# A bilinear gather on GpSimd: each row's gathers wait until the row before has landed

## The chip, the cores and the metric

The kernel runs on one core of one Trainium2 chip. The core has five engines that run beside each other and meet at semaphores: TensorE (PE in the profile), VectorE (DVE), ScalarE (ACT), GpSimd (POOL) and SyncE (SP, which issues most of the DMAs). Sixteen DMA engines move the data. The metric is the device time of one execution in microseconds (us), from the first instruction to the end; smaller is better.

## The reference, cut to what matters

Four layers are applied to an image batch of 4 x 128 x 128 x 64 numbers (32-bit floats). Each takes the group norm of the running sum and adds its result to it:

```
x = x + conv3x3(gn(x))                 # then a 64 x 64 product
x = x + deformable_conv(gn(x))         # the layer of this change
x = x + focal_modulation(gn(x))        # depthwise 3x3, 5x5, 7x7, gates, norm
x = x + triangle(gn(x))                # row-by-row products of two operands, norm, gate
```

The second layer predicts, for every pixel, for each of 2 channel groups and 9 taps, an offset in x and y. It reads the group-normed image at that place by bilinear interpolation, that is four neighbours weighted and summed, and then convolves the sampled values:

```
loc = clip(grid + tap + offsets)                       # (B, H, W, 9, 2) for each group
out = wa*gather(y0,x0) + wb*gather(y1,x0) + wc*gather(y0,x1) + wd*gather(y1,x1)
s   = depthwise3x3(out) -> pointwise                   # 288 channels -> 32, for each group
```

Where to read is known only when the offsets have been computed. So the samples are fetched by indirect DMAs, whose addresses come from a table of indices.

## The kernel before, in words

For every image a table is written to memory whose entries hold, for each group and pixel, a pair of neighbouring values; an indirect DMA reads 512 bytes for each of the 128 pixels of an image row, which is all four neighbours of 32 channels. One image row needs 2 groups x 9 taps = 18 such DMAs (`GK`), each 64 KB. There are 4 x 128 = 512 image rows and so 9216 gathers.

Work goes in steps of four rows (`ROWS`), 32 steps to an image (`PER`), 128 in all. Each of the four rows `r` has its own buffer `gat[r]`, its own slice `idx[:, r, :]` of the indices and its own semaphore `landed[r]`. A gather adds 16 to that semaphore when its data has arrived, so after step `n` the count of row `r` is `16 * GK * (n + 1)`.

GpSimd's part is the function `step` at line 536, run in a hardware loop (line 549) for each image. For row `v = 4n + r` it waits until VectorE has given the indices (`idx_given`, line 539) and has finished with the buffer's last contents (`summed`), counts the row (`started`, line 541) and issues 18 gathers (line 543). Then it goes on to the next row. Both awaited counts run ahead by four rows at the start. GpSimd's queue is in order, so whatever waits in it holds up all that stands behind.

VectorE's part is `row` (line 1668). It waits for `landed[r]`, copies the indices of the same `r` of the next step into `idx` (line 1656), multiplies the gathered values by the bilinear weights (line 1678), and adds up the four neighbours (line 1685), which releases the buffer. Once per step it also computes the next step's indices and weights (lines 1634 to 1652). TensorE turns the sums (lines 1294 and 1298), ScalarE copies them out (lines 1008 and 1012), and TensorE does the convolution as matmuls (line 1307).

Beside the rows, the other layers of the neighbouring images are woven into the same loops by `drive`, `shares` and `weave`: a table of stages says which layer's part runs in which steps, and each engine's part of it stands at fixed places between the parts of the rows. `AHEAD` stages prepare images that come later, `BEHIND` stages finish the image before. One of the latter is the depthwise stage, 8 steps for each of three images: TensorE multiplies by banded matrices (line 1163), which SP loads in pieces of 768, 1280 and 1792 KB (line 668) as soon as TensorE has done with the last. After the last image's rows its own `BEHIND` stages run alone, with no gathers.

Of the kernel before, what the change touches and what calls it, by code (L numbers as in the profile page):

```python
# [41 lines left out]
GK = G * K9  # L42
# [148 lines left out]
def build(nc, x, mats, vecs, conv_kt, conv_w, off_w, dw_w, pw_w, dw_b, gate_w, base_loc, base_idx, taps,  # L191
          out):
    ctx = ExitStack()
    with ctx:
# [6 lines left out]
        def sems(*names):  # L201
            return tuple(ctx.enter_context(nc.semaphore(n)) for n in names)
# [150 lines left out]
        with nc.Block() as block:  # L353
            @block.sync
            def _(sp):
                for dst, src in ((kt, conv_kt), (w0, conv_w), (mat[:], mats), (vec[:], vecs), (pw, pw_w), (dwb, dw_b),
                                 (dw, dw_w), (offw[:], off_w), (gw[:], gate_w), (base0[:], base_loc),
                                 (gbase[:], base_idx)):
                    sp.dma_start(dst, src).then_inc(loaded, 16)
                sp.wait_ge(loaded, 16 * N_LOAD)  # L360
# [72 lines left out]
        landed = sems(*(f"landed{r}" for r in range(ROWS)))  # L433
# [75 lines left out]
        with nc.Block() as block:  # L509

            @block.gpsimd
            def _(pool):

                def shift_upper(t):
                    nc.gpsimd.tensor_scalar(xn[C:P, 4 * t + 1:4 * t + 5, 1:W + 1],
                                            xb[C:P, t * TILE:(t + 1) * TILE].rearrange("p (h w) -> p h w", w=W),
                                            gn[C:P, 0:1], gn[C:P, 1:2], ALU.mult, ALU.add).then_inc(upper, 1)

                pool.wait_ge(gn_done, 1)
                pool.wait_ge(padded, 1)  # L520
                for t in range(TB):
                    shift_upper(t)
                pool.wait_ge(upper, TB)
                for m in range(MCH):
                    for dy in range(3):
                        for dx in range(3):
                            nc.gpsimd.tensor_scalar(wk[:, m, dx, (3 - dy) * C:(4 - dy) * C], pw[:, m, 0:C],
                                                    dw[:, m, 3 * dy + dx:3 * dy + dx + 1], None, ALU.mult)\
                                .then_inc(wk_ready, 1)
                pool.wait_ge(wk_ready, N_ZERO + MCH * K9)  # L530
                pool.wait_ge(gn_done, 2)
                for t in range(TB):
                    shift_upper(t)
                pool.wait_ge(upper, 2 * TB)

                def step(n, b):
                    for r in range(ROWS):
                        v = n * ROWS + r
                        pool.wait_ge(idx_given, v + 1)  # L539
                        pool.wait_ge(summed, v + 1)  # L540
                        pool.sem_inc(started, 1)  # L541
                        for k in range(GK):
                            nc.gpsimd.indirect_dma_start(  # L543
                                gat[r][:, k % K9 * G + k // K9, :], None, table[b].rearrange("(n e) -> n e", e=PAIR),
                                bass.IndirectOffsetOnAxis(ap=idx[:, r, k:k + 1], axis=0))\
                                .then_inc(landed[r], 16)

                for b in range(NB):
                    with pool.Fori(b * PER, (b + 1) * PER) as n:  # L549
                        step(n, b)  # L550
# [1300 lines left out]
```

## Time and profile before

| | |
|---|---|
| three timed runs | 12348.97, 12353.93, 12355.17 us; median 12353.93 |
| the profiled execution's own time | 12354.69 us |
| its span, first to last instruction | 12352.9 us |
| busy in the span: PE, DVE, ACT, POOL | 63%, 42%, 14%, 71% |
| gathers (line 543) | 9216, 8736.2 us busy, 948 ns each in the mean |
| queue of the gathers | 604.57 MB, 19.3% of the 16 DMA engines' time |
| queue of SP's transfers | 596.71 MB, 14.8% |

How to read it: "busy" is the share of the span in which an engine worked on an instruction; register, branch and semaphore instructions don't count, nor does the issuing of DMAs. For GpSimd, whose gathers are written out by the engine, they do count. A name such as "gathered<-table,idx" says what an instruction writes and reads, "L543" is line 543 of the kernel. Idle time before an instruction is put down to what ended it. A "q" behind an engine's name (POOLq) is its sequencer, which reads the program, waits at semaphores and hands instructions to the engine.

### The profile page before, as it was taken

To read this page: it belongs to the slowest core of one execution; us is meant where nothing else is said; L and a number is where in the kernel's file an instruction comes from. 1 tells how busy PE (TensorE), PEld (TensorE's weight loads), DVE (VectorE), ACT (ScalarE), POOL (GpSimd) and SP (SyncE) were. 2 spreads that over 40 slices of the span, in tenths; PEclk is the share of its full clock that TensorE was granted. 3 is DMA by queue.
4 is the path that set the end of the run, shared out by engine and by line. 5 is a ranking of instruction groups with operands and counts; after the bars stand their busy time and mean duration, and the time that the engine had idled before them with its cause. 6 is when DMAs were issued, how large, how long until landed. Compare 5 with 4: busy or idle time off the path is not lost.

```text
span 12352.9 us, 102336 instructions
## 1 busy us (share of the span) xinstructions
PE 7780.7 (63%) x30934; PEld 5504.5 (45%) x30934; DVE 5157.2 (42%) x5993; ACT 1778.5 (14%) x2822; POOL 8786.8 (71%) x9300
## 2 busy tenths in 40 slices
PE   5676667666467765554457765655456775655488
PEld 3444434444346643433336643443335653343374
DVE  3444443434344443343344444344344444344333
ACT  1011111110011112110011111210001111211015
POOL 4777777777777777777777777777777777777700
PEclk8787778777678877776678887776678887877699
DMA  2333333333244423432234422332234432343271
GB/s 93 101 90 101 109 87 108 108 94 99 74 124 156 136 64 82 112 93 61 70 100 150 151 81 69 105 102 74 56 81 145 154 111 61 92 116 91 57 249 56
DMA packets 878204, 1254.74 MB, mean 102 GB/s; under 512 B 183385, under 2 KB 663065, under 8 KB 859993
## 3 DMA queue, kind: packets, MB, share of 16 engines
q0 software_dynamic: 294912, 604.57, 19.3%
q1 hardware_dynamic: 511784, 596.71, 14.8%
q10 hardware_dynamic: 71344, 51.39, 1.3%
q8 instruction: 89, 1.46, 0.0%
q14 instruction: 75, 0.61, 0.0%
HBM read 1069.42 MB, written 245.43 MB: 106 GB/s over the span
## 4 chain that ended last, share of the span: by engine, by line
POOL 69%; issue 23%; PE 4%; DVE 1%; DMA 0%; POOLq 0%; ACT 0%; DVEq 0%; SPq 0%; ACTq 0%; PEldq 0%
POOL gathered L543 69%; PE stage L1163 2%; PE stage L1035 1%; PE acc L1035 0%; DMA gathered<-table,idx 0%; DVE srow L1685 0%; PE pt L1035 0%; DVE gathered L1678 0%; POOLq L541 0%; PE wtb L1035 0%; PE acc L1307 0%; POOLq L549 0%; POOLq L539 0%; ACT room L911 0%; ACT room L915 0%
## 5 line engine op out<-in xcount | busy, mean ns | idle before, releaser
L543 POOL DMA_INDIRECT gathered<-table,idx x9216 | 8736.2, 948 | 2841.7 <-issue 2805.2
L1307 PE MATMUL acc<-stt,room 128*128 128x256 f32 (+2 forms) x15360 | 4216.9, 430 | 314.2 <-ACT stt L1008 314.2
L1307 PEld LDWEIGHTS acc<-stt,room 128*128 128x128 f32 (+1 forms) x15360 | 3194.5, 217 | 1254.5 <-issue 413.0
L1294 PE MATMUL pt<-mat,srow 128*128 128x128 f32 x2048 | 526.0, 406 | 3656.2 <-DVE srow L1685 3656.2
L1656 DVE COPY idx<-idxn 128x18 uint32<-128x18 uint32 x512 | 97.9, 191 | 5221.8 <-DMA gathered<-table,idx 5209.8
L1294 PEld LDWEIGHTS pt<-mat,srow 128*128 128x128 f32 x2048 | 339.6, 202 | 3924.1 <-DVE srow L1685 3912.7
L1685 DVE TENSOR_REDUCE srow<-gathered 128x576 f32<-128x2304 f32 x512 | 2075.8, 4054 | 1.8
L1008 ACT ACTIVATE stt<-pt 128x1024 f32<-128x1024 f32 (+1 forms) x512 | 415.9, 812 | 6932.8 <-PE pt L1294 6929.3
L1678 DVE TENSOR_TENSOR gathered<-gathered,wtb 128x2304 f32<-128x2304 f32 x512 | 1305.7, 2550 | 63.1 <-DMA gathered<-table,idx 62.7
L1035 PE MATMUL stage<-room,mat 128*128 128x512 f32 (+1 forms) x1360 | 820.0, 737 | 284.1 <-DVE room L1600 81.4
L1163 PEld LDWEIGHTS stage<-room 128*128 128x128 f32 x6784 | 831.6, 205 | 33.7 <-issue 32.1
L1163 PE MATMUL stage<-room 128*128 128x128 f32 x6784 | 832.4, 288 | 14.6 <-DMA room<-toep 11.4
L1035 PEld LDWEIGHTS stage<-room,mat 128*128 128x128 f32 x1360 | 310.9, 253 | 627.4 <-issue 337.6
L1102 PE MATMUL stage<-room,offw 128*72 (+1 forms) x768 | 382.8, 652 | 50.2 <-PEq L483 36.7
L1081 PE MATMUL stage<-room,cw 128*128 (+1 forms) x768 | 358.9, 623 | 40.0 <-PEq L483 36.9
L1012 ACT ACTIVATE stt<-pt 64x256 f32<-64x256 f32 (+1 forms) x512 | 166.7, 326 | 1495.8 <-PE pt L1298 1494.5
L1634 DVE TENSOR_TENSOR loc<-off,base 128x144 f32<-128x144 f32 x128 | 39.4, 308 | 754.1 <-DMA off<-offs 743.4
L1081 PEld LDWEIGHTS stage<-room,cw 128*128 128x128 f32 x768 | 150.8, 202 | 227.2 <-issue 226.6
L1102 PEld LDWEIGHTS stage<-room,offw 128*72 128x72 f32 x768 | 116.1, 159 | 274.4 <-issue 263.5
L1035 PE MATMUL stage<-room,scaled 128*128 x336 | 204.9, 709 | 15.6 <-SPq L483 6.9
L895 ACT ACTIVATE room<-stage 128x512 f32<-128x512 f32 x192 | 115.3, 601 | 680.0 <-PE stage L1163 679.7
L1298 PE MATMUL pt<-mat,srow 128*64 128x128 f32 x512 | 186.5, 364 | 1.1 <-ACT stt L1008 1.1
(212 smaller groups left out, 4158.2 us busy)
## 6 DMA issues: line engine op xcount, KB each, us to landing
gathered<-table,idx POOLq DMA_INDIRECT x9216
room<-toep SPq DMA_DIRECT2D x48, 1792.0 KB
room<-toep SPq DMA_DIRECT2D x64, 1280.0 KB, 6.0
room<-toep SPq DMA_DIRECT2D x64, 768.0 KB, 6.3
table<-room SPq DMA_DIRECT2D x64, 512.0 KB, 2.9
toep<-in_taps SPq DMA_DIRECT2D x128, 224.0 KB, 3.6
gathered<-toep SPq DMA_DIRECT2D x16, 1792.0 KB
toep<-in_taps SPq DMA_DIRECT2D x128, 160.0 KB, 3.2
```

What stands on the lines that cost most here:

```text
L543: nc.gpsimd.indirect_dma_start(gat[r][:, k % K9 * G + k // K9, :], None, table[b].rearrange("(n e) -> n e", e=PAIR), bass.IndirectOffsetOn ...
L1008: nc.scalar.activation(stt[:, SLOT_OF[r], 0:4, 1:W + 1], over_slots(r, pt[:]), ACT.Copy)\
L1012: nc.scalar.activation(stt[0:C, SLOT_OF[r], 4, 1:W + 1], over_slots(r, pt[0:C, 0, :]), ACT.Copy)\
L1035: return nc.tensor.matmul(dst, w, r, start=True, stop=True)
L1081: ins = nc.tensor.matmul(PB[u][:], cw0[:, 2 * k:2 * k + 2, :].rearrange("p a c -> p (a c)"), window(k // 3, k % 3, t), start=(k == 0), sto ...
L1102: ins = nc.tensor.matmul(PB[0][0:2 * NOFF, :], offw[:, k, :], window(k // 3, k % 3, t), start=(k == 0), stop=(k == 5))
L1163: ins = nc.tensor.matmul(PB[2 * u + l % 2][:, c * W:(c + 1) * W], band(b, l, u)[:, c * k + dx, :], cin[l][u][:, c, at:at + W], start=(dx = ...
L1294: ins = nc.tensor.transpose(pt[:, m, :], srow[r % 2][:, m * P:(m + 1) * P], M["ident"])
L1298: nc.tensor.transpose(pt[0:C, 0, :], srow[r % 2][:, (MCH - 1) * P:KC], M["ident"])\
L1307: ins = nc.tensor.matmul(sums_of[:, pairs, :], wk[0:kk, m, dx, at:at + P], stt[0:kk, slots, m, dx:dx + W], start=start and m == 0 and dx == 0,
L1678: tt(g4, g4, wb, ALU.mult).then_inc(weighted, 1)
L1685: nc.vector.tensor_reduce(srow[r % 2][:].rearrange("p (s c) -> p s c", c=CG), gat[r][:].rearrange("p s (q c) -> p s c q", q=4), AX.X, ALU. ...
```

## The change

One line is added at the end of each row in GpSimd's loop. After it has issued the row's 18 gathers, GpSimd waits until the count of that row's semaphore says that all 18 have landed, and only then begins the next row. Nothing else is changed: the buffers, the indices, the order of the gathers and all other engines' programs are as they were.

```diff
                         for k in range(GK):
                             nc.gpsimd.indirect_dma_start(
                                 gat[r][:, k % K9 * G + k // K9, :], None, table[b].rearrange("(n e) -> n e", e=PAIR),
                                 bass.IndirectOffsetOnAxis(ap=idx[:, r, k:k + 1], axis=0))\
                                 .then_inc(landed[r], 16)
+                        pool.wait_ge(landed[r], 16 * GK * (n + 1))
```

## Rows read from the trace of the kernel before

**Rows 1.** The page: busy time (share) xinstructions of each engine; the ending chain's shares.

```profile
PE 7780.7 (63%) x30934; PEld 5504.5 (45%) x30934; DVE 5157.2 (42%) x5993; ACT 1778.5 (14%) x2822; POOL 8786.8 (71%) x9300
...
POOL 69%; issue 23%; PE 4%; DVE 1%; DMA 0%; POOLq 0%; ACT 0%; DVEq 0%; SPq 0%; ACTq 0%; PEldq 0%
```

**Rows 2.** Line 543 alone: min/median/max ns, first and last start; idle before it until.

```profile
L543 POOL DMA_INDIRECT gathered<-table,idx x9216: 940/944/1462, 180.7 to 11723.9; - x197
...
  issue: 2805.2, 9206
```

**Rows 3.** Timeline where gathers begin: start, us, engine, line, operation [idle before <-releaser].

```profile
179.57 0.18 DVE L1656 COPY idx<-idxn 128x18 uint32<-128x18 uint32 x1 [3.16 <-ACTq L483]
...
180.74 1.16 POOL L543 DMA_INDIRECT gathered<-table,idx  x1 [33.76 <-DVE idx L1656]
...
182.20 0.94 POOL L543 DMA_INDIRECT gathered<-table,idx  x1 [0.30 <-issue]
```

**Rows 4.** GpSimd's sequencer by line: min/median/max ns, first and last start us.

```profile
L541 POOLq EVENT_SEMAPHORE  x512: 42/43/43, 179.8 to 11687.5; - x171
...
L509 POOLq DRAIN  x1: 20778/20778/20778, 11710.0 to 11710.0; - x1
```

**Rows 5.** The chain in order of time, where GpSimd's loop goes round: start, us, what.

```profile
6021.40 0.03 POOLq L549
...
6021.84 0.04 POOLq L541
```

**Rows 6.** Timeline of a quiet stretch: a row's 18th gather, and VectorE's copy.

```profile
6012.92 0.94 POOL L543 DMA_INDIRECT gathered<-table,idx  x1 [0.30 <-issue]
...
6015.48 0.18 DVE L1656 COPY idx<-idxn 128x18 uint32<-128x18 uint32 x1 [15.27 <-DMA gathered<-table,idx]
```

**Rows 7.** Timeline at the last gather of all, and VectorE's first work on it.

```profile
11723.88 0.94 POOL L543 DMA_INDIRECT gathered<-table,idx  x1 [0.30 <-issue]
...
11726.43 2.55 DVE L1678 TENSOR_TENSOR gathered<-gathered,wtb 128x2304 f32<-128x2304 f32 x1 [15.86 <-DMA gathered<-table,idx]
```

**Rows 8.** Timeline of a depthwise step: landings, SP's band loads, 18th gathers.

```profile
3808.08 0.18 DVE L1656 COPY idx<-idxn 128x18 uint32<-128x18 uint32 x1 [4.19 <-DMA gathered<-table,idx]
...
3824.06 3.03 SPq L668 DMA_DIRECT2D room<-toep  x2
...
3825.13 0.94 POOL L543 DMA_INDIRECT gathered<-table,idx  x1 [0.30 <-issue]
...
3830.15 0.17 DVE L1656 COPY idx<-idxn 128x18 uint32<-128x18 uint32 x1 [15.17 <-DMA gathered<-table,idx]
...
3846.96 4.81 SPq L668 DMA_DIRECT2D room<-toep  x2
...
3847.88 0.94 POOL L543 DMA_INDIRECT gathered<-table,idx  x1 [0.30 <-issue]
...
3854.78 0.28 DVE L1656 COPY idx<-idxn 128x18 uint32<-128x18 uint32 x1 [16.04 <-DMA gathered<-table,idx]
```

**Rows 9.** Busy us by engine in stretches of that step; last: PEclk, DMA share, GB/s.

```profile
3829.00:3832.00 3.00, 2.96 (x13) 1.98 (x11) 1.85 (x2) 0.00 (x0) 2.39 (x3) 1.00 1.02 399
3832.00:3835.00 3.00, 0.00 (x0) 0.00 (x0) 2.96 (x3) 0.00 (x0) 2.20 (x3) 1.00 0.52 176
...
3858.00:3861.00 3.00, 0.00 (x0) 0.00 (x0) 2.86 (x5) 0.00 (x0) 2.39 (x3) 0.75 0.75 281
```

**Rows 10.** Timeline: first and last of 66 late rows in depthwise stretches, 18th gather and copy.

```profile
3574.07 0.94 POOL L543 DMA_INDIRECT gathered<-table,idx  x1 [0.30 <-issue]
...
3579.79 0.22 DVE L1656 COPY idx<-idxn 128x18 uint32<-128x18 uint32 x1 [14.87 <-DMA gathered<-table,idx]
...
9991.62 0.95 POOL L543 DMA_INDIRECT gathered<-table,idx  x1 [0.30 <-issue]
...
9998.45 0.36 DVE L1656 COPY idx<-idxn 128x18 uint32<-128x18 uint32 x1 [15.46 <-DMA gathered<-table,idx]
```

**Rows 11.** The chain in order of time: a landing among the late ones elsewhere.

```profile
561.86 8.33 DMA gathered<-table,idx
```

## The prediction

> **What bounds the kernel now.** I read the page first: GpSimd (POOL) is busy 71% of the span, more than any other engine, and the chain that ended last runs through its gather line for 69% and through "issue" for 23% [rows 1]. "Issue" is time in which nothing that the profile shows was awaited, so the next question is whose it is. The gather line taken by itself answers it: 9216 indirect DMAs, median 944 ns each, from 180.7 to 11723.9 us, and before 9206 of them the engine sat idle for "issue", 2805.2 us in all, 0.30 us each time [rows 2]. So GpSimd writes gathers without a pause from the first to the last, one per (11723.9 - 180.7) / 9215 = 1.253 us, a row of 18 in 22.5 us, and it waits for nobody. VectorE, TensorE and ScalarE follow it; VectorE sat idle 15.27 us before a row's data came in [rows 6]. After the last gather, 12352.9 - 11724.8 = 628 us are left that this change does not touch.
>
> The second thing to see is that GpSimd's sequencer runs far ahead of the engine. Its final drain begins at 11710.0 and lasts 20.8 us [rows 4], while the last gather starts only at 11723.88 [rows 7]: 13.9 / 1.25 = 11 gathers stood queued. The semaphore work at a row's boundary is therefore done long before the engine gets there, and the boundary costs nothing beyond the ordinary 0.30 us.
>
> **What the change does to a boundary.** It adds one wait after each row's 18th gather. Queued behind the wait are the row counter, the next row's two waits and the next 18 gathers, so the sequencer can no longer run ahead: when the row has landed, the queue in front of the engine is empty and has to be filled again. Nobody else gains a wait of his own, but everybody waits for the later gathers. The wait removes no work and no bytes. Those next two waits are met long before: the first four rows of indices are given at the start, and after that row v + 4 gets its indices when row v lands. I take them at nothing; if VectorE came too late with them, it would have to be late by three rows.
>
> *Landing.* The trace does not show GpSimd awaiting a landing, but VectorE does it on the same semaphore, and while it idles its index copy begins with the landing. In a quiet stretch the 18th gather starts at 6012.92 and the copy at 6015.48: 2.56 us [rows 6]. In the very last row, with no gather behind it, it is 11726.43 - 11723.88 = 2.55 us [rows 7]. I take 2.55, which is 2.55 - 0.94 = 1.61 us after the gather has left the engine.
>
> *Restart.* The only time the engine starts gathers from an empty queue is the beginning: the index copy that released it ends at 179.57 + 0.18 = 179.75, the gather starts at 180.74, 0.99 us later [rows 3]. A boundary adds the sequencer's arithmetic. At every fourth that is the loop's end, from 6021.40 to the end of the semaphore step at 6021.88, 0.48 us [rows 5], of which the step's 0.04 is already inside the 0.99; at the others I count one arithmetic step, 0.03 us like the first of the loop's [rows 5]. Averaged, (3 x 0.03 + 0.44) / 4 = 0.13. Restart: 0.99 + 0.13 = 1.12. From below, it can't well be under the 0.30 us that stands between two gathers with the queue full [rows 2]; from above, that first gather also took 1.16 us where others take 0.94 [rows 3], 0.22 more if every first of a row does so. I keep 1.12, since it is the same operation in the same situation.
>
> Per quiet boundary: 1.61 + 1.12 - 0.30 = 2.43 us. There are 511 of them (the wait after row 512 has nothing behind it): 2.43 x 511 = 1242 us.
>
> *Late rows.* Not all rows are quiet. Counted over the trace, 402 of 512 land within 2.8 us, 110 later. Of these, 66 lie in the three stretches in which the depthwise stage of an earlier image runs beside the rows (the first lands after 3579.79 - 3574.07 = 5.72 us, the last after 6.83 [rows 10]; mean 5.73, so 3.2 over a quiet one), and 44 elsewhere with a mean of 1.5 over (the worst like the 8.33 us at 561.86 [rows 11]). As they stand they would add 66 x 3.2 + 44 x 1.5 = 277 us. The depthwise ones will move, though. SP's band loads follow the landing of the row before by 16 to 17 us (3824.06 after 3808.08, 3846.96 after 3830.15 [rows 8]) and then fill the DMA engines (share 1.02 [rows 9]). Now the 18th gather starts 17.0 and 17.7 us after that landing, at the head of the burst (3825.13, 3847.88 [rows 8]). Afterwards it starts 1.12 + 17 x 1.25 = 22.4 us after it. The shorter burst, whose engines are half idle again in 3832 to 3835, ends near 3833.5, 25.4 us after the landing: 3 us of it are left, and with some 0.5 us for the gathers held up (an estimate) the row lands after 3.5 us instead of 5.02. The longer one, still at 0.75 in 3858 to 3861 [rows 9], ends near 3860.3, 30.1 us after: 7.7 + 0.5 = 8.2 us instead of 6.90. The third load of a step moves less than either and I count it as the shorter. Mean 5.07, 2.5 over a quiet one: 66 x 2.5 = 166. The other 44 I leave at 66.
>
> **Sum.** 1242 + 166 + 66 = 1474 us. The profiled execution took 12354.7 us (span 12352.9), 0.8 above the median of the three timed runs, so nothing is taken off: 12354.7 + 1474 = 13829, forecast 13830 us, 12% slower.
>
> Where the page differs: the Trainium skill, DMA: Bandwidth & Descriptors, "Anatomy of one DMA", gives a GpSimd DMA 2.0 us plus bytes over 436 GB/s, for one of these (64 KB) an estimate of 2.15 us, mostly the receipt of the last write. This trace shows 2.55 from the engine's start; by the page's figure the sum would be 0.40 x 511 = 204 us smaller.
>
> **Rivals.**
> *The restart is cheap.* If the sequencer holds the next row's first gather decoded behind the wait, only the ordinary 0.30 us is left: 0.82 x 511 = 419 us less, 13410. For it: 0.99 was measured once, on the first gather of the program. Against it: that engine had then stood for 33.8 us with its instructions waiting, as well prepared as it could be. Chance 0.13.
> *Restart and landing cost more.* Each row's first gather takes 1.16 us as the first one did (0.22 x 511 = 112 us), and no depthwise row gains from the shift (45 us more): 13986. Chance 0.12.
> *Not slower after all.* The 0.30 us between gathers could be the price of the full queue: the sequencer blocked, and handing over only when a place falls free. With the queue never full it would vanish, 17 x 0.30 = 5.1 us per row against the 2.43 + 0.45 paid: 2.22 x 511 = 1134 us better than before, 11220. It decides the sign once the pause falls under 0.30 - 2.88 / 17 = 0.13 us. Against it: after the first gather, with almost nothing queued, the second already follows at 0.30 [rows 3]. Nor do gathers land sooner once fewer are under way: the last row, with nothing behind it, took 2.55 like the others [rows 7]. (The Trainium skill, same page, "Latency and other measured facts", speaks for sooner, with a smaller fixed cost under lighter memory load; the trace does not show it.) Chance 0.02.
> *The wait does not bite,* since the semaphore counts from the program's start and its value might be reached early. The target is the count through this very row, so the row's own 18th gather must have landed. 12354. Chance 0.02.
>
> **How the numbers follow.** Forecast 0.71, the rivals 0.13, 0.12, 0.02 and 0.02. The forecast's own range is 13640 to 13930: depthwise excess gone (-166) or as now (+45), and the restart 0.1 off either way (51). With the two rivals of its side, in part, 8 times in 10 the time lies in 13420 to 14050. What a measurement of this kernel can tell from no change is 0.2%, 25 us. Slower by more than that 0.96, within it 0.02, faster 0.02.
>
> **What would show it.** In the changed profile, GpSimd's gather line should keep 944 ns and some 8700 us busy, but have about 511 idle times before it that are released by the gathers' landing, of about 2.7 us in a quiet row (1.61 + 1.12), 1450 to 1700 us in all, and a row period near 25 us. A restart of 0.3 us between the landing and the next gather, or a first gather of 1.16 us in every row, settles the first two rivals. The sequencer's row steps should stand just after each landing, not 14 us ahead. The stretch after the last gather should stay 628 us. In the depthwise stretches two of three late rows should land sooner than now and one later. The prediction fails if the pause inside a row changes, if the quiet landing moves from 2.55, or if GpSimd is found waiting for VectorE's indices.

## The result, and the profile after

The kernel with the wait takes 13702.35 us (median of 8 runs, 13699.12 to 13708.48) against 12352.77 for the kernel before (8 runs beside it, 12348.97 to 12355.17): a ratio of 1.1093, interval 1.1081 to 1.1105. It is 1350 us slower, 11%. The forecast was 13830 with a range of 13420 to 14050. The profiled execution took 13705.68 us, its span 13703.9; before, the span was 12352.9. So the two traces differ by 1351.0 us, and that sum is taken apart here.

The page of the kernel after: busy time (share) xinstructions of each engine, the shares of the chain that ended last, and GpSimd's gather line.

```profile
PE 7829.8 (57%) x30934; PEld 5534.3 (40%) x30934; DVE 5148.0 (38%) x5993; ACT 1776.9 (13%) x2822; POOL 8789.4 (64%) x9300
...
POOL 59%; issue 23%; DMA 11%; PE 3%; DVE 1%; ACT 0%; POOLq 0%; PEldq 0%; PEld 0%; DVEq 0%; SPq 0%; ACTq 0%
...
L543 POOL DMA_INDIRECT gathered<-table,idx x9216 | 8738.7, 948 | 4190.1 <-issue 2827.4
```

Against [rows 1] every engine runs as many instructions as before, and GpSimd is busy for 8789 us where it was 8787. TensorE's same matmuls take 49 us more in all, but its share of the chain is no larger, 3% against 4%. What is new is "DMA 11%" in the chain, which stood at 0%: the end now depends on landings. 11% of 13704 is some 1500 us; a landing in the chain is counted from the start of its gather, so the figure still holds the gather's own 0.94 us.

The gather line taken alone (min/median/max ns, first and last start, then the engine's idle time in us and how often, by what ended it):

```profile
L543 POOL DMA_INDIRECT gathered<-table,idx x9216: 938/944/1452, 183.2 to 13077.1; - x197
...
  issue: 2827.4, 8766
  DVE idx L1657: 1243.6, 406
  DMA gathered<-table,idx: 119.0, 44
```

Against [rows 2]: the median of 944 ns is the same, and the stretch from the first to the last gather is (13077.1 - 183.2) - (11723.9 - 180.7) = 1350.7 us longer. That is the whole difference. Counted over the trace, the pause from the end of a row's 18th gather to the next row's first is 2.943 us in the mean (median 2.500, and 2.459 in the quiet rows inside a step) where it was 0.305: 2.638 x 511 = 1348 us. The pause inside a row is 0.305 us in both. The tail behind the last gather ends 2.3 us sooner and the first gather starts 2.5 us later, which cancel.

Here the view has a trap. It puts 406 pauses down to "DVE idx", as if GpSimd waited for VectorE's indices, 44 to the landing, and hides 62 more boundaries in "issue". Only the first of the 406, before the program's first gather, is a wait for indices ([rows 3] has it in the kernel before); the other 405 are boundaries. A timeline of two boundaries shows why (start, us, engine, line, operation, [idle before <-releaser]); the first is the loop's end, the second an ordinary one:

```profile
6007.77 0.94 POOL L543 DMA_INDIRECT gathered<-table,idx  x1 [0.30 <-issue]
...
6011.64 0.94 POOL L543 DMA_INDIRECT gathered<-table,idx  x1 [2.92 <-issue]
...
6032.89 0.94 POOL L543 DMA_INDIRECT gathered<-table,idx  x1 [0.30 <-issue]
...
6035.44 0.18 DVE L1657 COPY idx<-idxn 128x18 uint32<-128x18 uint32 x1 [5.67 <-DMA gathered<-table,idx]
...
6036.32 0.94 POOL L543 DMA_INDIRECT gathered<-table,idx  x1 [2.48 <-DVE idx L1657]
```

VectorE's copy is released by the same landing and mostly stands just before the next gather, but it writes the indices of the row four further on than the one that landed. The next row's were given three rows earlier. The first experiment below has the same indices and no such pause.

The chain in order of time at the same two boundaries (start, us, what) divides the pause:

```profile
6007.77 2.61 DMA gathered<-table,idx
...
6010.40 0.03 POOLq L550
...
6010.83 0.04 POOLq L541
6010.87 0.77 issue
6011.64 0.94 POOL gathered L543
...
6032.89 2.53 DMA gathered<-table,idx
6035.44 0.19 DVE idx L1657
6035.63 0.69 issue
6036.32 0.94 POOL gathered L543
```

The landing comes 2.61 and 2.53 us after the 18th gather started, the next gather 6011.64 - 6010.38 = 1.26 and 6036.32 - 6035.42 = 0.90 us after that. At the loop's end the sequencer's branch work (L550) lies between; at the other boundaries it does not.

GpSimd's sequencer no longer runs ahead. By line, as [rows 4]:

```profile
L541 POOLq EVENT_SEMAPHORE  x512: 42/43/43, 182.3 to 13055.1; - x171
...
L509 POOLq DRAIN  x1: 5942/5942/5942, 13079.8 to 13079.8; - x1
```

The final drain begins 2.7 us after the last gather started (13077.12), just when that has landed; before it began 13.9 us ahead of the last gather.

### The profile page after: what moved, and what is told of

Its sections match the earlier page's. It is cut to its first block, busy times and chain, and to the rows that moved or that the text cites. A ratio compares the mean times of both kernels' runs of the same rounds, so it can differ in the third digit from the quotient of the medians.

```text
span 13703.9 us, 102464 instructions
## 1 busy us (share of the span) xinstructions
PE 7829.8 (57%) x30934; PEld 5534.3 (40%) x30934; DVE 5148.0 (38%) x5993; ACT 1776.9 (13%) x2822; POOL 8789.4 (64%) x9300
## 4 chain that ended last, share of the span: by engine, by line
POOL 59%; issue 23%; DMA 11%; PE 3%; DVE 1%; ACT 0%; POOLq 0%; PEldq 0%; PEld 0%; DVEq 0%; SPq 0%; ACTq 0%
POOL gathered L543 59%; DMA gathered<-table,idx 11%; PE stage L1164 2%; PE stage L1036 1%; DVE idx L1657 0%; PE acc L1036 0%; PE pt L1036 0%; PE wtb L1036 0%; POOLq L550 0%; PE acc L1308 0%; DVE srow L1686 0%; PEldq L483 0%; PEld acc L1308 0%; DVE gathered L1679 0%; ACT room L912 0%
```

## The experiments

The theory: a boundary's price is the landing of the awaited gather plus a restart of the emptied queue, less whatever GpSimd still has queued behind the awaited gather. The rivals differ from one experiment to the next and stand with it. All kernels of a group of experiments ran on one chip beside runs of the kernel before, which had 12348.39 us in the first group (the first four below), 12352.57 in the second (the next four) and 12373.64 in the third.

**Waiting for the row before.** For three of four rows GpSimd waits, at the same place, for the row before instead of the row itself.

```diff
-                        pool.wait_ge(landed[r], 16 * GK * (n + 1))
+                        if r:
+                            pool.wait_ge(landed[r - 1], 16 * GK * (n + 1))
```

> The wait stays in GpSimd's queue but asks for the row before (at the end of rows 1 to 3 of each step, 384 waits), which landed some 20 us earlier. Theory (the cost is the time until the own row has landed plus the refilling of an empty queue): the wait is always met, the sequencer stays ahead of the engine, 12353 us within 25. Rival (any such wait in the queue breaks the run-ahead, and each costs a restart of 0.90 us in place of the ordinary 0.30): 384 x 0.6 = 230 more, 12580 us.

Measured 12350.54 us, ratio 1.0001 (0.999 to 1.0012): no price. The gather line alone:

```profile
L543 POOL DMA_INDIRECT gathered<-table,idx x9216: 940/944/1486, 182.3 to 11723.2; - x197
...
  issue: 2805.4, 9205
```

These are [rows 2] again. So 384 wait instructions in the queue cost nothing as such, and GpSimd isn't short of indices. What costs is that the awaited data isn't there yet.

**Waiting for 17 of the 18.** In rows 0 to 2 the 18th gather counts on a semaphore of its own, and GpSimd waits for the first 17. Row 3 does not wait. VectorE waits for both semaphores.

```diff
-                        pool.sem_inc(started, 1)
+                        pool.sem_inc(composed, 1)
...
-                                .then_inc(landed[r], 16)
+                                .then_inc(landed[r] if k < 17 or r == 3 else tail[r], 16)
+                        if r < 3:
+                            pool.wait_ge(landed[r], 16 * 17 * (n + 1))
...
-                    dve.wait_ge(landed[r], 16 * GK * (n + 1))
+                    dve.wait_ge(landed[r], 16 * (GK if r == 3 else 17) * (n + 1))
+                    if r < 3:
+                        dve.wait_ge(tail[r], 16 * (GK - 17) * (n + 1))
```

> In rows 0 to 2 of each step (384 boundaries) GpSimd waits for the first 17 gathers only; the 18th counts on a semaphore of its own, for which VectorE alone waits. Theory: the 17th lands 1.25 us sooner, so the next row starts 2.51 - 1.25 + 0.90 = 2.16 us after the 18th's start instead of 1.25: 0.91 x 384 = 350 us, and most of the late rows' 207 us stay: 12890 us, between 12800 and 12950. Rival (the price is that of stopping at all: whatever is awaited, the queue drains and refills for 2.16 us above the ordinary): 384 x 2.16 + 207 = 1036 more, 13390 us.

Measured 12965.69 us (12954.02 and 12977.35), ratio 1.0492 (1.0457 to 1.0526). The theory's 12890 was 75 too low, just outside its range, and the rival's 13390 is out. A quiet boundary of it in the timeline:

```profile
6011.17 0.95 POOL L544 DMA_INDIRECT gathered<-table,idx  x1 [0.30 <-issue]
6013.27 0.95 POOL L544 DMA_INDIRECT gathered<-table,idx  x1 [1.15 <-DMA gathered<-table,idx]
```

The pause is 1.15 us; its median over the 278 quiet boundaries with a wait is 1.16. One queued gather should take 1.25 off the 2.459 of the kernel after, leaving 1.21. The other 0.05 is the landing: in quiet rows it took 2.46 us in this and the other three traces of the first group, 2.51 to 2.52 in all others. So the pause is 0.86 us over the ordinary one, x 384 = 330. The profile now names the landing as releaser, too, in 356 pauses: here VectorE's copy mostly comes after the 18th and so after GpSimd's wait. The profiled execution took 629 us more than the kernel before, and its pauses 600: the 330, and 270 for late rows. Another 22 us are the gathers' own, 950 ns in the mean where it was 948; so it is in four of the traces below (the third row, 14, and 16 both times), and why was not tried. Counted over the trace, the awaited 17th gathers' excess over a quiet landing is 268 us, near the 281 of the 18th in the kernel before, where the kernel after has 207: with the shorter pause they aren't moved out of the loads.

**Waiting for 16 of the 18.** The same with 16 in the place of 17.

> As the run with 17, with the first 16 gathers awaited in rows 0 to 2. Theory: the 16th lands when the 18th starts (2.51 - 2.50), the next row's first gather is ready 0.91 us after that, before the engine is free at 1.25: a quiet boundary costs nothing, and only late rows are left, 100 to 190 us: 12450 to 12540 us. Rival (the price of stopping at all): 13390 us as with 17.

Measured 12531.08 us (12482.19 and 12579.97), ratio 1.014 (1.0043 to 1.0237). The median is in the theory's range, the slower execution above it; the rival's 13390 is out. The median pause is 0.305 us: two queued gathers, 2.50 us, cover the 2.459 of a quiet boundary. The pauses add 197 us in all, over the trace, and all of it stands where the awaited gather landed late (94 boundaries); at the 290 quiet ones the pause is the ordinary one.

**A second wait in the row.** The wait of the change stays, and rows 0 to 2 also wait after their 9th gather, with the two halves on semaphores of their own.

```diff
                         for k in range(GK):
...
+                            if k == 8 and r < 3:
+                                pool.wait_ge(landed[r], 16 * 9 * (n + 1))
+                                pool.sem_inc(composed, 1)
+                        if r < 3:
+                            pool.wait_ge(tail[r], 16 * (GK - 9) * (n + 1))
+                        else:
+                            pool.wait_ge(landed[r], 16 * GK * (n + 1))
```

> The wait of the change, and in rows 0 to 2 of each step a second one after the 9th gather, for the first nine (384 more waits). Theory (2.51 us is the latency of the last gather, not a backlog of 18): each added wait costs the same 2.51 + 0.90 - 1.25 = 2.16 us, 830 us, and 50 to 250 us for those that meet a band load: 13702 + 980 = 14680 us. Rival (the landing grows with the number of gathers under way, so that after nine it is about half): 384 x 0.9 = 350 more, 14050 us.

Measured 14496.64 us, ratio 1.173 (1.1696 to 1.1764). Neither figure is hit; the theory's 14680 missed by 183 and the rival's 14050 by 447. Three waits in the timeline: one in the middle of a row, quiet (the 9th and the 10th gather); the end of that row (the 18th and the next row's first); and the middle of the next row, where the 9th landed late:

```profile
5990.70 0.95 POOL L544 DMA_INDIRECT gathered<-table,idx  x1 [0.30 <-issue]
5993.98 0.94 POOL L544 DMA_INDIRECT gathered<-table,idx  x1 [2.33 <-DMA gathered<-table,idx]
...
6003.96 0.94 POOL L544 DMA_INDIRECT gathered<-table,idx  x1 [0.30 <-issue]
...
6007.29 0.94 POOL L544 DMA_INDIRECT gathered<-table,idx  x1 [2.39 <-DVE idx L1664]
...
6017.27 0.94 POOL L544 DMA_INDIRECT gathered<-table,idx  x1 [0.30 <-issue]
...
6021.94 0.94 POOL L544 DMA_INDIRECT gathered<-table,idx  x1 [3.73 <-DMA gathered<-table,idx]
```

The 384 added waits cost 858 us, 2.235 each over the ordinary pause, and the waits at the rows' ends 49 us less than in the kernel after. The landing after nine gathers isn't shorter: 2.48 us in the 297 quiet cases, against 2.47 after the rows' ends of the same trace. So the rival falls: from 9 gathers to 18 the landing does not grow. An added wait in a quiet place costs 2.03, somewhat less than a quiet boundary of the change (2.459 - 0.305 = 2.15), mostly since its restart takes 0.80 us and not 0.90; the next row's two waits do not stand behind it. The theory had put it at 2.16, which makes some 50 of the 183 us; the 87 late landings cost 81 us where its sum has 150, and the rows' ends make the 49.

**One row in four, the loop's end.** The wait stands for the fourth row of a step alone.

```diff
+                        if r == ROWS - 1:
+                            pool.wait_ge(landed[r], 16 * GK * (n + 1))
```

> The wait of the change in row 3 of each step only (128 waits, 127 with a row behind). Theory: row 3 meets no band load and its boundary goes through the loop's end, 2.51 + 1.19 - 1.25 = 2.45 us each: 311 more, 12664 us. Rival (the later rows of a step make up for a pause that comes once in four, since they no longer stop): 12353 us. A plain quarter of the whole price would be 12690 us.

Measured 12666.53 us, ratio 1.0255 (1.0226 to 1.0285), 2.5 us from the theory. A boundary costs 314 / 127 = 2.47 us (the last has nothing behind it). In the timeline the step's first row follows its predecessor thus:

```profile
6009.28 0.94 POOL L543 DMA_INDIRECT gathered<-table,idx  x1 [0.30 <-issue]
6013.01 0.94 POOL L543 DMA_INDIRECT gathered<-table,idx  x1 [2.79 <-issue]
```

The row's landing to the next gather is 1.20 us in the mean, against 1.19 in the kernel after. No VectorE work is named here although the pause is there: of the 127 loop-end pauses the view puts 62 down to "issue" and 65 to VectorE's copy.

**One row in four, the third.** The same for `r == ROWS - 2`. Its landings meet a band load in many depthwise steps, those of the fourth row in none.

> The wait of the change in row 2 of each step only (128 waits). Theory: no loop's end here, 2.51 + 0.90 - 1.25 = 2.16 us each, 276, and this is the row whose landing the largest band loads delay, 85 to 105 us in all by the rows of before and after: 12710 to 12735 us, more than for row 3 although the quiet boundary is cheaper. Rival (no matter which row): as for row 3.

Measured 12729.24 us (12717.89 and 12740.6), ratio 1.0306 (1.0276 to 1.0336), within the theory's range. A boundary costs 377 / 128 = 2.94 us, and 2.84 by the pauses of the profiled execution, whose gathers took 21 us more themselves. Its restart is shorter than at the loop's end (0.90 against 1.20) and still it is dearer: 27 of the third rows land late, 87 us over a quiet landing in all, and no fourth row does.

**A quarter of the band loads.** In the kernel after, and likewise in the kernel before, SP loads for the first three images only one of four parts of each banded matrix. The rest keeps what stands in the two buffers, which GpSimd clears at the start (not in the cut below), so the depthwise results of these images are not the reference's.

```diff
-                            sp.dma_start(band(b, l, u).rearrange("p n q -> p (n q)"),
-                                         toep[l][ds(q, 1)].rearrange("k p c t -> p (k c t)"))\
+                            if b < LAST:
+                                dst, src = band(b, l, u)[:, 0:TAPS[l], :], toep[l][ds(q, 1), :, 0:1, :]
+                            else:
+                                dst, src = band(b, l, u), toep[l][ds(q, 1)]
+                            sp.dma_start(dst.rearrange("p n q -> p (n q)"), src.rearrange("k p c t -> p (k c t)"))\
```

> The changed kernel, with SP loading only a quarter of each band in the depthwise stages beside the rows (the rest of the band keeps other values, so this layer's numbers are not the reference's), and two buffers cleared by GpSimd in the prologue. Theory (late rows are gathers held up by band loads): of the 154 us that the depthwise stretches add above quiet rows nearly all goes, 13702 - 140 = 13560 us. Rival (VectorE's or TensorE's work in those stretches holds them up): 13705 us.

> The kernel before with the same quarter bands. Theory and rival alike: GpSimd waits for no landing, so nothing is gained, 12353 us, 5 more or less for the cleared buffers; it shows that the band loads cost nothing until someone waits for a landing.

With the wait 13580.49 us, ratio 1.0995 (1.0963 to 1.1027); without it 12354.23, ratio 1.0001 (0.999 to 1.0012). So lighter loads are worth nothing to the kernel before and 122 us to the kernel after. In the gather line alone:

```profile
  issue: 2827.5, 8766
  DVE idx L1660: 1126.9, 406
  DMA gathered<-table,idx: 120.2, 44
```

One line has moved, by 1243.6 - 1126.9 = 117 us, over the same 406 pauses. Counted over the trace, the late rows' excess over a quiet landing falls from 207 to 92 us, and in the depthwise stretches from 154 to some 33. That these late landings come from the band loads is thereby shown; the theory's 13560 was 20 too low, since the quarter loads still delay the third row of a step, to 3.56 us in the mean.

**Waiting for 14 of the 18.** As with 17, for the question whether late rows go free as well when four gathers stay queued.

> As the runs with 17 and 16: in rows 0 to 2 of each step GpSimd waits for the first 14 gathers. Theory: the 14th lands 4 x 1.25 - 2.51 = 2.49 us before the 18th starts, so a landing may be 2.49 + 1.25 - 0.90 = 2.84 us late before the engine stands still; in the kernel before the rows 0 to 2 exceed that by 53 us in all: 12353 + 53 = 12406 us, between 12360 and 12450. Rival (stopping costs whatever is awaited, if less than for 17): 12530 us like 16 or above.

Measured 12380.33 us against 12373.64, ratio 1.0005 (0.9995 to 1.0016): free within the interval, where the theory had 53 us left for late rows. (All nine executions lie above the eleven beside them, by 7 us between the medians.)

```profile
L544 POOL DMA_INDIRECT gathered<-table,idx x9216: 941/947/1465, 181.8 to 11749.7; - x197
...
  DMA gathered<-table,idx: 20.8, 66
```

The 66 pauses put down to a landing, 0.32 us each, all but one stand inside rows. Of the 384 boundaries with a wait only four have a pause over 0.4 us, and all together 1.2 us more than the ordinary. The theory had moved only the covering, not the gather waited for. In [rows 8] the 14th gather starts four periods before the 18th, at 3825.13 - 5.0 = 3820.1, and with a quiet 2.5 us has landed at 3822.6, before SP issues the load at 3824.06. It isn't a late one. The 16th, from 3822.6 to 3825.1, runs into the load's first microsecond. The traces of the two runs bear this out: beside the depthwise stages 65 of the 72 awaited 14th gathers land within 2.8 us, and only 11 of the 72 awaited 16th (7 in the second run below). Elsewhere another 94 of the 14th land late, but four gathers cover 4 x 1.25 - 2.15 = 2.85 us of delay, and five in all exceed that.

**16 of the 18 again**, for the scatter.

> The run with 16 once more, since its two executions lay 98 us apart (12482 and 12580). Theory: quiet boundaries cost nothing, and the delayed rows in excess of 0.34 us give up to 243 us by the rows of before: 12450 to 12600 us, and the executions differ by which gathers meet a band load. Rival (one of the two was disturbed): all executions near one of the two values.

Measured 12587.22 us (12547.21 to 12604.27), ratio 1.0166 (1.0137 to 1.0196). Executions of this kernel do differ by 57 us, where those of the kernels before and after agreed within 10 in the eight runs each of the result. That the 16th gather stands at the edge of the band load, so that a small shift decides whether it is caught, would explain it, but what shifts was not tried: it stays open.

## Why the prediction was right, and by how much it was off

**The mechanism.** Shown. The queue is emptied at each boundary (sequencer and drain above), the price is landing plus restart, one queued gather takes a period off it and two make a quiet boundary free.

**The landing.** Forecast 2.55 us from the engine's start, measured 2.51 in the mean over 437 quiet rows; the kernel before had 2.51 over its 402 as well, so the two single rows taken for it [rows 6, 7] were a little high. (2.55 - 2.51) x 511 = 20 us too much. By the Trainium skill, DMA: Bandwidth & Descriptors, "Anatomy of one DMA" (2.0 us plus bytes over 436 GB/s), an estimate for 64 KB is 2.15 us; with it the measured sum would be 0.36 x 511 = 184 us smaller, and the trace does not bear it out.

**The restart.** This is the term that was off most. Forecast 1.12 us, measured 0.97 in the mean: 0.90 for the rows inside a step and 1.19 at the loop's end. Inside a step the forecast had 0.99 + 0.03 = 1.02, at the loop's end 0.99 + 0.44 = 1.43. So the 0.99 itself, read from the program's first gather [rows 3], was 0.1 too much for one that happens every row, and the loop's end adds 0.30 to it and not 0.41. 0.15 x 511 = 77 us.

**The late rows.** Forecast 232 us (166 + 66), measured 207 in 75 rows: 154 in 57 depthwise rows and 53 in 18 elsewhere. The shift was right in kind: over all depthwise steps the first three rows' landings went from 5.27, 5.17 and 5.91 us in the mean to 2.80, 4.12 and 6.97 (by the semaphore's count), two sooner and one later. The three sizes, 3.5, 3.5 and 8.2, were each off by 0.6 to 1.2 us, and that their errors went both ways is the luck in 166 against 154. The same depthwise step as in [rows 8], now with each row's 18th gather, its landing and the next row's first gather:

```profile
4215.50 0.94 POOL L543 DMA_INDIRECT gathered<-table,idx  x1 [0.30 <-issue]
...
4218.08 0.18 DVE L1657 COPY idx<-idxn 128x18 uint32<-128x18 uint32 x1 [5.08 <-DMA gathered<-table,idx]
...
4240.18 0.94 POOL L543 DMA_INDIRECT gathered<-table,idx  x1 [0.30 <-issue]
...
4243.79 0.17 DVE L1657 COPY idx<-idxn 128x18 uint32<-128x18 uint32 x1 [18.81 <-DMA gathered<-table,idx]
...
4265.98 0.94 POOL L543 DMA_INDIRECT gathered<-table,idx  x1 [0.30 <-issue]
...
4272.95 0.18 DVE L1657 COPY idx<-idxn 128x18 uint32<-128x18 uint32 x1 [20.57 <-DMA gathered<-table,idx]
4273.64 0.94 POOL L543 DMA_INDIRECT gathered<-table,idx  x1 [6.71 <-DVE idx L1657]
```

The shorter burst's row lands after 3.61 us (forecast 3.5, before 5.02), the longer one's after 6.97 (forecast 8.2, before 6.90), and the third kind, counted at 3.5, after 2.58: the 18th gather has moved out of that load. The forecast took a row to land 0.5 us after its burst's end. Windows of that step (busy us by engine; last: granted clock, DMA share, GB/s) do not show that:

```profile
4238.00:4241.00 3.00, 3.00 (x14) 2.35 (x14) 0.00 (x0) 0.00 (x0) 2.39 (x3) 1.00 1.02 419
4241.00:4244.00 3.00, 0.43 (x3) 0.03 (x1) 0.21 (x2) 0.00 (x0) 0.12 (x1) 1.00 0.53 200
...
4270.00:4273.00 3.00, 1.27 (x6) 0.75 (x5) 0.05 (x1) 0.00 (x0) 0.00 (x0) 1.00 1.02 414
4273.00:4276.00 3.00, 0.00 (x0) 0.00 (x0) 2.96 (x4) 0.00 (x0) 1.89 (x2) 0.87 0.34 123
```

The shorter burst fills about half of 4241 to 4244, so it is over some 1 us before its row lands at 4243.79. The longer one still fills a third of 4273 to 4276, though its row has landed by 4272.95.

**The sum.** 1474 - 77 - 25 - 20 = 1352, against 1351.0 measured. All three terms were too high, so none of them made up for another. The lower end of the forecast's own range does not come out of its terms: 13829 - 166 - 51 = 13612, not 13640; the measured time lies above both.

**The rivals.** The cheap restart falls: a gather needs 0.90 us after the landing, not 0.30. The dear one falls as well: apart from the program's first, a row's first gather takes 0.94 us, and two of three depthwise rows gained. The 0.30 us inside a row did not vanish with the short queue (0.305 in both). And the wait does bite.

## What to carry to other kernels

An engine that issues DMAs in order and waits for the one just issued pays the landing plus the refilling of its queue. Here that was 2.15 us over the ordinary pause in a quiet row, and less by the period of every gather still queued behind the awaited one: two left over made it free in a quiet stretch, four or a full row everywhere, within 7 us. So wait for something older, and look where another queue's bursts fall, since a wait turns a late landing that nobody minded into lost time. When a profile names a releaser, ask whether it is only woken by the same event: here it named VectorE's copy at 405 boundaries, and that copy served a row three behind the waiting one.

## What the runs showed that was not expected

The restart from an empty queue is steady: 0.894 to 0.910 us from the landing to the next gather at 383 of the 384 boundaries inside a step, in the kernel after and in the one with two waits alike. It goes with what the sequencer has to do in between: 0.80 after the added wait in the middle of a row, 1.19 round the loop's end. Of the rows' first gathers only the program's own takes 1.16 us; the next longest takes 1.00.

A gather that meets a band load lands after 3 to 8 us where 2.5 is usual, in a stretch whose DMA share is 1.02; and if it is not awaited, that costs nothing at all (12354.23 against 12352.57 with a quarter of the loads).
